# Multiplications of the identity by itself, put into TensorE's head before the first tile

### Which function is being tuned?

```python
def act_quant(x):
    scale = 127.0 / jnp.clip(jnp.max(jnp.abs(x), axis=-1, keepdims=True), 1e-05, None)
    return jnp.clip(jnp.round(x * scale), -128.0, 127.0) / scale
def weight_quant(w):
    scale = 1.0 / jnp.clip(jnp.mean(jnp.abs(w)), 1e-05, None)
    return jnp.clip(jnp.round(w * scale), -1.0, 1.0) / scale
scale = cond @ norm_w.T + 1.0
ms = jnp.mean(x * x, axis=-1, keepdims=True)
h = x * (scale[:, None, :] * jax.lax.rsqrt(ms + EPS))
u = h @ up_w.T
val, gate = jnp.split(u, 2, axis=-1)
h = val * jax.nn.gelu(gate, approximate=False)
y = act_quant(h) @ weight_quant(down_w).T     # straight-through terms cancel
return y + x
```

### What was edited?

TensorE gets 32 products of the bf16 identity by itself (128 x 128 by 128 columns) behind the turn of the condition's peak, and 26 more behind `spread_rs(0)`. They write the first 128 columns of bank 2 of `ps_v`, which nobody reads before tile 2 overwrites them. They wait for nothing and signal nothing.

```diff
+            def keep_busy(count):
+
+                for _ in range(count):
+                    pe.matmul(ps_v[:, 2, 0:P], ident_top, ident_top, start=True, stop=True)
+
...
             turn(2, peak[:, 2:3]).then_inc(cs_rows, 1)
+            keep_busy(32)
             pe.wait_ge(cs_step, 2)
             turn_peak(0)
             spread_rs(0)
+            keep_busy(26)
             turn_peak(1)
```

### What does the profiler show before the change?

The page is one execution under the profiler, slowest core; times in us unless marked ns, Lnnn a source line. Parts: engine busy times, 40 slices in busy tenths (PEclk is TensorE's granted clock), DMA queues, the critical chain, the costliest instruction groups (busy, mean ns, idle before and its releaser), DMA issues.

```text
span 750.2 us, 14185 instructions
## 1 busy us (share of the span) xinstructions
PE 728.4 (97%) x5394; PEld 531.6 (71%) x5422; DVE 561.1 (75%) x1126; ACT 348.3 (46%) x677; POOL 100.0 (13%) x137
## 2 busy tenths in 40 slices
PE   3999999999999999999999999999999999999998
PEld 2544444444577887888768887788878887688864
DVE  5467777888789776888668885898758886587757
ACT  5788866443154542455324543255424442143424
POOL 2211377773314000000000000000000000000000
PEclk9999999999999999999999999999999999999999
DMA  8877584756645545343543445343453333453202
GB/s 330 282 267 238 177 273 131 226 182 213 204 135 171 168 155 159 116 142 100 186 130 117 129 127 171 109 158 118 141 162 102 100 99 119 127 173 104 98 29 85
DMA packets 44788, 117.33 MB, mean 156 GB/s; under 512 B 5424, under 2 KB 5680, under 8 KB 43568
## 3 DMA queue, kind: packets, MB, share of 16 engines
q1 hardware_dynamic: 44720, 116.42, 48.4%
HBM read 99.62 MB, written 16.78 MB: 155 GB/s over the span
## 4 chain that ended last, share of the span: by engine, by line
PE 76%; DVE 13%; issue 5%; ACT 4%; DMA 0%; DVEq 0%; SPq 0%; POOL 0%; ACTq 0%
PE ps_v L582 13%; PE ps_v L584 13%; PE ps_v L583 13%; PE ps_y L704 12%; PE ps_g L584 5%; PE ps_g L583 5%; PE ps_g L582 5%; DVE h L1142 2%; DVE h L1220 2%; ACT g L811 2%; DVE h_max L1155 2%; PE ps_v L768 1%; PE ps_v L600 1%; PE ps_v L602 1%; PE ps_g L602 1%
## 5 line engine op out<-in xcount | busy, mean ns | idle before, releaser
L582 PE MATMUL ps_v<-x_hi,w_hi 128*128 128x256 f16 x968 | 264.5, 273 | 4.0 <-DVE ps_g L1125 1.7
L583 PE MATMUL ps_v<-x_lo,w_hi 128*128 128x256 f16 x968 | 264.3, 273 | 0.0
L584 PE MATMUL ps_v<-x_hi,w_lo 128*128 128x256 f16 x968 | 264.3, 273 | 0.0
L793 ACT COPY ps_g<-ps_v 128x256 f32<-128x256 f32 x96 | 34.3, 357 | 214.2 <-PE ps_v L584 214.2
L804 ACT ACTIVATE g<-ps_g,w_unscale 128x512 f32<-128x512 f32 x128 | 87.3, 682 | 66.9 <-PE ps_g L584 66.8
L1155 DVE TENSOR_TENSOR h_max<-g,h_max 128x512 f32<-128x512 f32 x120 | 84.6, 705 | 35.5 <-ACT g L811 28.1
L811 ACT ACTIVATE g<-h 128x512 f32<-128x512 f32 x128 | 81.3, 635 | 62.5 <-DVE h L1142 61.3
L1130 DVE TENSOR_TENSOR ps_v<-ps_v,p 128x256 f32<-128x256 f32 x96 | 41.2, 430 | 91.0 <-PE ps_v L584 91.0
L582 PEld LDWEIGHTS ps_v<-x_hi,w_hi 128*128 128x128 f16 x968 | 94.8, 98 | 20.2 <-DVE ps_g L1125 3.1
L583 PE MATMUL ps_g<-x_lo,w_hi 128*128 128x256 f16 x392 | 107.1, 273 | 0.0
L584 PE MATMUL ps_g<-x_hi,w_lo 128*128 128x256 f16 x392 | 107.1, 273 | 0.0
(11 more groups left out here) (137 smaller groups left out, 916.8 us busy)
## 6 DMA issues: line engine op xcount, KB each, us to landing
w_lo<-w_lo_dram SPq DMA_DIRECT2D x96, 448.0 KB, 3.3
q<-in_up_t_dram SPq DMA_DIRECT2D x16, 512.0 KB, 4.3
xt<-in_x_cols_dram SPq DMA_DIRECT2D x8, 1024.0 KB, 4.8
res<-in_x_rows_dram SPq DMA_DIRECT2D x26, 256.0 KB, 3.5
out_dram<-res SPq DMA_DIRECT2D x26, 256.0 KB, 2.7
sums<-in_up_t_dram SPq DMA_DIRECT2D x12, 512.0 KB, 4.3
xs<-in_x_rows_dram SPq DMA_DIRECT2D x22, 256.0 KB, 3.7
w_lo_dram<-w_lo SPq DMA_DIRECT2D x16, 256.0 KB, 4.3
```

Source lines behind the costliest of these rows:

```text
L582: pe.matmul(to, w_hi[:, wh:wh + P], hi, start=start and kt == 0, stop=False, skip_group_check=True)
L583: pe.matmul(to, w_hi[:, wh:wh + P], lo, start=False, stop=False, skip_group_check=True)
L584: last = pe.matmul(to, w_lo[:, wl:wl + P], hi, start=False, stop=(kt == 1), skip_group_check=True)
```

### How fast was the old version?

| | before |
|---|---|
| median of 3 runs | 754.31 us |
| the profiled execution | 751.99 us, span 750.2 us |
| TensorE matmul busy | 728.4 us (97%) |
| VectorE, ScalarE, GpSimd busy | 561.1, 348.3, 100.0 us |
| matmul busy in 8 to 12 us, 12 to 16, 16 to 20, 20 to 24 | 1.08, 0.90, 4.00, 4.00 us |
| products begun in the same four stretches | 5, 5, 25, 34 |
| granted clock in each of them | 1.00 |

### Faster or slower?

Change in run time: -0.37%.

The changed kernel took 750.14 us (median of 7 runs, 749.38 to 752.66), the kernel before beside it 753.49 us (7 runs, 752.77 to 754.40): a ratio of 0.9963 with a 95% interval of 0.9948 to 0.9978, or 3.35 us less. In a later comparison the same kernel took 751.09 us (10 runs) against 752.68 us (25 runs), a ratio of 0.9982 (0.9972 to 0.9993), or 1.6 us less. It is faster in both; the size differs.

What follows compares the result with a forecast made beforehand. Operand-making by VectorE, ScalarE and GpSimd bounds the head, TensorE everything from tile 0. Tile 0's 1.7 us, limited to 1.4 by weight tile 2's peak, plus up to 0.3 earlier start gave 1.4 to 1.7: 752.7 us, range 751.7 to 754.2.

Steps and rivals of the forecast that it cites:

- TensorE begins tile 0 at its lower rate, and the granted-clock column doesn't show it: Tile 0: products 1 to 16 every 0.21 us (1.2 GHz), the next 32 every 0.11, though the clock reads 1.00.
- The added products fit the idle gaps: Head: 32 products take 3.4 us in a 3.81 gap, 26 take 2.8 in 2.77; delay at most 0.1 us.
- The prediction's way to a slower kernel: Head: weight loads make each added product 0.2 us, delaying the first peak's turn 2.6 us; about 755.5 us, chance 0.06.
- The first batch raises the clock at about 10.5 us, and it stays up: Head: the first 32 products bring the higher rate from about 10.5 us, kept over the last idle 1 to 2 us.
- Tile 0 saves 1.7 us, and the sum is 1.4 to 1.7 us: Tile 0: 16 products save 0.105 us each, about 1.7; with the next limit and earlier start, 1.4 to 1.7 in all.
- The forecast starts from 754.31 us: Whole kernel: the time before the change, a median of three runs, from which the forecast of 752.7 us was made.
- The gain of 1.6 us itself: Whole kernel: the forecast saving, within the summed 1.4 to 1.7 us, giving 752.7 us; chance of faster 0.50.
- Tile 0 starts 0.3 us earlier because the spread of the root mean squares is faster: Head: the spread, 1.12 us at the low rate, runs faster and can start tile 0 some 0.3 us earlier.
- Weight tile 2's peak is the next limit: Behind tile 0: this peak, ready at 21.07 us, lets tile 1 start at about 21.2 instead of 22.65, 1.4 us earlier.
- What is won in tile 0 reaches the end: After tile 0: the 1.4 to 1.7 us carry to the end because TensorE's turns pace the later weight preparation.

### Why the prediction named the cause but missed the time

The main cause of the outcome is the rate of tile 0's products. Before, tile 0 began at 1.2 GHz (256 columns in 0.21 us) and took 6.90 and 7.49 us in two traces; with the added products, which brought TensorE to 2.4 GHz before it began, it took 5.45 us in the trace where the clock stayed there. The same 58 instructions with 4 columns each in place of 128 left the time where it was (752.40 us, ratio 0.9995, 0.9985 to 1.0004) and tile 0 at 7.87 us in the slowest of its ten runs, so neither the instructions nor their weight loads bring the gain.

- **TensorE begins tile 0 at its lower rate, and the granted-clock column doesn't show it: right.** In both traces of the kernel before the column reads 1.00 while products of 256 columns come every 0.21 us. In these traces it showed only falls that came after a first rise. The pace of the starts has to be read.

- **The added products fit the idle gaps: right.** In the changed kernel's two traces the 32 took 3.62 us and ended 1.3 to 1.6 us before the first peak's turn; in two others with an earlier load, 0.5 and 0.6 us before it. The 26 took 2.97 us at the lower rate and ended within 0.05 us of the second peak (15.75 us). The prediction's way to a slower kernel, 0.2 us for each product because of its weight load, did not occur: each took 0.11 us at the lower rate. The Trainium skill, page "TensorE: Matmul & The Clock Gate", section "Part 1: The HAM clock gate (the "warmup" mystery)", gives 107 ns for such a product at the lower rate and about 56 ns at the upper; the traces agree, with 3.62 us for 32 and, at the upper rate, 0.67 us from the start of 12 to the product behind them in the run with 30 more added products.

- **The first batch raises the clock at about 10.5 us, and it stays up: wrong in three of four traces that had the batch, and in the fourth it didn't last.** In one trace of the changed kernel it rose between 10.2 and 12.1 us, and then fell during tile 0, which took 6.90 us again. In the other it was still low at 11.9 us (the spread of the root mean squares took 1.12 us) and rose at the end of the second batch; with 30 more added products it was low at 11.1 us as well. With the first batch alone tile 0 started low and took 6.55 us. With the second batch alone tile 0 took 5.64 us and the kernel 750.43 us against 753.29 (ratio 0.9967, 0.9954 to 0.9980): the batch next to tile 0 does most of the work. The fall was not reckoned with. It is seen in one trace, where the mean clock is 0.998; 6 of the 17 runs of the changed kernel have that mean, and their times average 752.3 us, the other 11 average 750.6. The 1.7 us between them is what 3.4 us at half rate cost. With the second batch alone no run of five had a mean clock under 0.999, and with both batches and 30 more products in and behind the second none of ten.

- **Tile 0 saves 1.7 us, and the sum is 1.4 to 1.7 us: the term that was mis-sized.** This is the step that failed in the time. It was taken from one trace of before, in which the rise came 3.45 us after tile 0's start. In a second trace it came 4.6 us after, and tile 0 took 7.49 us. Against 5.45 us in the changed kernel the saving is 1.45 and 2.0 us, not one figure, and the run with 4 columns each had a tile 0 of 7.87 us, with the rise after 5.4. The 5.45 us hold some 0.2 us of waits, for the third quarter's operand and for weight tile 2's peak; a later start had 5.24. The profile before had a warning: its profiled execution took 751.99 us, while the three timed runs took 753.48 to 754.40. The trace was a fast run, and its tile 0 was read as the usual one. Of 39 later runs of the kernel before, 6 were under 751.99 us. The same page and section of the Trainium skill state that the number of slow products varies from run to run in one kernel; 3.45 against 4.6 us in two traces of the kernel before agree.

- **The forecast starts from 754.31 us: too high.** That was the median of three runs; with seven it is 753.49 us, and two later sets of 25 and 14 runs gave 752.68 and 753.29. This is 0.8 us of the 2.6 by which 752.7 missed 750.14.

- **The gain of 1.6 us itself: met in the average, by luck.** Over both comparisons the kernel before averages 752.86 us (32 runs) and the changed one 751.17 us (17 runs), 1.7 us less. But the runs without a fall are 2.3 us under the kernel before and those with it 0.6 us: a saving that was taken too small and a fall that nobody reckoned with offset each other.

- **Tile 0 starts 0.3 us earlier because the spread of the root mean squares is faster: not seen.** In both traces of the changed kernel it starts at 16.42 and 16.44 us against 15.69 and 15.71, because ScalarE's first pass over weight tile 0, which waits for a load, began at 9.93 and 10.11 us instead of 9.10 and 9.22. In the four other kernels with added products it began at 9.01 to 9.48, so this is the spread of the loads and no cost that the added products always bring. From that pass to tile 0 the one trace with a fast spread (0.65 us) took 6.33 us, the two of before 6.59 and 6.49: 0.16 and 0.26 us less. In the trace with 4 columns each the pass began at 9.01 us and tile 0 still only at 16.38; there the condition's peak was turned late (at 7.13 us, not 6.45) and the spread waited 0.99 us for VectorE. So 0.7 us of that kernel's long span, 752.1 us, lies ahead of tile 0 and is not its rate.

- **Weight tile 2's peak is the next limit: right.** In the changed kernel's trace without the fall it is ready at 21.81 us and its turn starts at 21.87, 0.13 us after product 48 would have let it.

- **What is won in tile 0 reaches the end: right.** From the turn behind tile 0 to the end all eight traces take 726.6 to 727.9 us, though the turn itself lies between 21.60 and 24.25.

What stays open is the exact size. Two comparisons of the same pair gave 3.35 and 1.6 us, and in the traces of the pair tile 0 accounts for 1.45 to 2.0 us of it, of which the later load took 0.7 back. The fastest of the runs (749.4 to 750.2 us) left no trace. Some of the difference can lie behind tile 0, where the traces differ by up to 1.3 us. Nearly all of that arises between 190 and 218 us after the turn behind tile 0, where TensorE waits for VectorE several times, the longest for 1.20 us in the first trace of before and for 0.53 to 1.07 us in the three shortest spans. Whether the earlier start of tile 1 causes this isn't shown: with 30 more added products the turn lies at 22.02 us and the wait is 1.53. Nor is it settled why the first batch alone gained 1.4 us (ratio 0.9983, 0.9974 to 0.9993) when its trace, the fastest of its ten runs, shows a slow tile 0.

### What carries over to other kernels?

An engine that idles in a kernel's head can start its first real work at half rate even if the profile's clock column says full: compare the pace of the first products with that of later ones. Filler that needs no data can raise the clock. Here it worked next to the real work (2.9 us between the medians) better than 5 us ahead of it (1.4 us), and it should be short enough for its gap at the lower rate (26 products of 128 columns in 2.98 us here). That idle time behind it lets the clock fall again is suggested by one trace and not shown by itself; with 30 more products in that place no run fell, and tile 0 started 1.2 us later in the trace than it could have. And before a stage's cost is taken from a single trace, hold the profiled execution's own time against the timed runs: here it lay 1.5 us under all three of them, and the cost to be saved was read too small. The same holds for the traces behind a change.

### What did the runs show of the hardware?

The clock rose 3.45 and 4.6 us after tile 0's start where no added products stood before it, 5.4 us after where they had only 4 columns, 2.7 us with the 32 of the first batch, and 0.8 us with the 26 of the second. With the same code and the same start to 0.02 us it differed by 1.2 us between two runs. It can fall in the middle of unbroken products: in the changed kernel it did so about 0.9 us after tile 0 began, when TensorE had idled 1.32 and 0.72 us shortly before, and stayed low for about 3.4 us. A fall can also cost nothing: in the trace of before the granted clock reads 0.77 in the last stretch, from 748 us on, where no product runs. With the first batch alone half of the runs show a mean clock of 0.995, about 7.5 us at half rate (0.005 x 750 / 0.5), yet they were hardly slower than the others (means of 751.9 and 751.6 us). The traced run is not one of them; part of that time may have lain where TensorE idles anyway.
